# Spike squares earlier on ScalarE, a reordered setup, and a drain that counts spikes on VectorE

**Profiler page.** How to read it: one execution, slowest core, us unless ns; L and a number is a source line. 1 busy time by engine, 2 the same in 40 slices (tenths; PEclk the granted TensorE clock), 3 DMA queues, 4 the chain that set the end, 5 groups by cost and what they waited for, 6 DMA issues and landing times.

```text
span 585.6 us, 7905 instructions
## 1 busy us (share of the span) xinstructions
PE 490.4 (84%) x2282; PEld 321.8 (55%) x2282; DVE 527.5 (90%) x844; ACT 351.3 (60%) x806; POOL 386.6 (66%) x204
## 2 busy tenths in 40 slices
PE   2683677459998999979898989889997989698995
PEld 2351235226576556746575657455674667366774
DVE  6799999999899889998999799989999799992647
ACT  4643233344656876688667775777659644664442
POOL 1148977686748786796769685868589677763011
PEclk9977567868989899989898999999899999899999
DMA  7495487448565549465854658563944597400102
GB/s 257 125 225 138 143 213 198 125 128 198 135 183 141 142 120 269 110 174 132 237 160 127 181 159 218 152 173 99 245 117 123 138 249 200 127 19 0 36 1 73
DMA packets 54779, 87.64 MB, mean 150 GB/s; under 512 B 5456, under 2 KB 19408, under 8 KB 54736
## 3 DMA queue, kind: packets, MB, share of 16 engines
q1 hardware_dynamic: 54160, 87.12, 55.8%
q10 hardware_dynamic: 576, 0.03, 0.1%
HBM read 78.74 MB, written 8.39 MB: 149 GB/s over the span
## 4 chain that ended last, share of the span: by engine, by line
PE 55%; POOL 12%; DVE 11%; issue 11%; ACT 9%; DMA 1%; ACTq 0%; DVEq 0%; POOLq 0%
PE p_c L404 13%; PE p_c L374 10%; POOL prod L1236 9%; PE p_a L308 8%; PE p_y L352 6%; DVE state L983 5%; PE p_c L365 4%; PE p_a L329 3%; ACT sign L698 2%; PE p_y L347 2%; POOL x1t L1252 2%; DVE p_u L973 1%; PE p_u L524 1%; PE p_a L302 1%; POOL xt L1252 1%
## 5 line engine op out<-in xcount | busy, mean ns | idle before, releaser
L1236 POOL TENSOR_TENSOR prod<-state,qf 128x1024 f32<-128x1024 f32 x128 | 303.5, 2376 | 130.2 <-DVE state L983 76.6
L983 DVE TENSOR_TENSOR_SCAN state<-ret,p_u 128x512 f32<-128x512 f32 x256 | 309.0, 1208 | 0.0
L973 DVE TENSOR_TENSOR p_u<-vrep,p_k 128x512 f32<-128x512 f32 x256 | 171.1, 674 | 0.1
L374 PE MATMUL p_c<-wproj_sb,ht 128*128 128x256 f32 x448 | 101.8, 381 | 0.0
L404 PE MATMUL p_c<-x1t,wfc_s 128*128 128x512 f32 x336 | 88.2, 411 | 8.4 <-POOL x1t L1252 8.4
L308 PE MATMUL p_a<-xt,wqkv_s 128*128 128x512 f32 x276 | 87.7, 459 | 7.3 <-DVE wqkv_s L1051 3.0
L374 PEld LDWEIGHTS p_c<-wproj_sb,ht 128*128 128x128 f32 x448 | 83.6, 190 | 16.8 <-issue 5.0
L352 PE MATMUL p_y<-prod,summer 128*32 128x512 f32 x512 | 75.1, 663 | 11.2 <-POOL prod L1236 11.2
L308 PEld LDWEIGHTS p_a<-xt,wqkv_s 128*128 128x128 f32 x276 | 56.9, 217 | 49.7 <-issue 22.5
L404 PEld LDWEIGHTS p_c<-x1t,wfc_s 128*128 128x128 f32 x336 | 63.6, 193 | 26.1 <-POOL x1t L1252 10.8
L682 ACT ACTIVATE hr<-p_c 128x512 f32<-128x512 f32 x56 | 33.3, 595 | 25.9 <-PE p_c L404 24.2
(11 more groups left out here) (184 smaller groups left out, 595.5 us busy)
## 6 DMA issues: line engine op xcount, KB each, us to landing
vrep<-v_rows SPq DMA_DIRECT2D x256, 256.0 KB, 4.3
xa<-in_x SPq DMA_DIRECT2D x9, 512.0 KB, 5.8
v_rows<-vf SPq DMA_DIRECT2D x16, 256.0 KB, 2.1
x<-in_x SPq DMA_DIRECT2D x7, 512.0 KB, 6.9
out<-x SPq DMA_DIRECT2D x7, 512.0 KB, 3.3
ht<-in_w_fc SPq DMA_DIRECT2D x1, 1024.0 KB, 7.5
wproj_sb<-in_w_proj SPq DMA_DIRECT2D x1, 1024.0 KB, 10.2
state<-in_w_qkv SPq DMA_DIRECT2D x1, 512.0 KB, 5.9
```

The lines of the kernel that those rows point to most:

```text
L374: last = pe.matmul(p_c[(u + 1) % 2][:, 0:D], ht[:, f, tokens(u)], wproj_sb[:, f, :], start=(f == 0), stop=(f == FT - 1))
L973: v.tensor_tensor(p_u[n % NU][:, :], vrep[:, n % NV, :], p_k[:, :], ALU.mult).then_inc(S["hebb_done"], 1)
L983: v.tensor_tensor_scan(state[:, s % NS, i, :], ret[:, r:r + 1].broadcast_to([P, L]), p_u[n % NU][:, :], 0.0, ALU.mult, ALU.add).then_inc(S ...
L1236: p.tensor_tensor(prod[:, s % NZ, :, :], state[:, s % NS, :, :], qf[:, s // HS, :].unsqueeze(1).broadcast_to([P, 2, L]), ALU.mult).then_in ...
```

**Starting point.**

| what | before |
| --- | --- |
| median of 3 runs | 592.0 us |
| the profiled execution, its time and its span | 587.41 us, 585.6 us |
| busy share of the span: PE, DVE, ACT, POOL | 84%, 90%, 60%, 66% |
| 66 to 508 us (442 us): PE, DVE, ACT, POOL busy | 386.94, 423.06, 285.30, 331.63 us |
| mean granted clock of TensorE, 66 to 508 us | 0.93 |
| setup: first product of keys and values starts | 30.35 us |
| setup: column means of key and query weights on TensorE | 14.28 us, 3.48 us long |
| setup: table products on VectorE (coef, wblk, summer) | 24.64 to 27.02 us |
| drain: copy of the last attention sums starts | 536.02 us |
| drain: first up projection, first down projection start | 549.93, 562.85 us |
| drain: last down projection ends | 578.03 us |
| drain: last addition ends | 583.46 us |

**Reference program.**

```python
q, k, v = split_heads(layernorm(x) @ W_qkv.T)            # 16 heads of 16
k = (k - mean(k)) / sqrt(var(k) + 1e-5)
def step(F, qkv_t):                                      # a scan over the 512 tokens
    q_t, k_t, v_t = qkv_t
    F = retention * F + coef * einsum('bhd,bhe->bhde', v_t, k_t)
    return F, einsum('bhde,bhe->bhd', W_LTM + F, q_t)
x = x + layernorm(scan(step) @ W_o.T)
h = square(relu(layernorm(x) @ W_fc.T))
y = h @ W_proj.T
# five steps of a membrane: mem = 0.9*mem + y - reset; count mem > 1, divide by 5
x = x + layernorm(spike_count(y) / 5)
```

**Modification.** In the steady batches ScalarE takes the squares of the second pair of spike tiles in slot 10 instead of slot 12, and the deviation of that norm in slot 11, ahead of the first two hidden tiles. In the setup TensorE takes the column means of the raw key and query weights right after those of the value weights; VectorE centres by them first and by heads after; the key scale stands before the query projection, and the tables are built after slot one. In the last batch the first pair of up projections starts with the high parts of its input, GpSimd makes the low parts one slot earlier, VectorE does the last read, one down projection moves behind the output projection, and VectorE counts the last spikes by comparisons, with the unscaled count (hence a third epsilon) in place of signs and sums on TensorE. ScalarE scales and GpSimd adds three of the last four tiles.

```diff
             def key_scale(b, half):
                 pe.wait_ge(S["k_spread"], at(2 * b + half + 1))
-                pe.wait_ge(S["q_done"], at(2 * b + half + 1))
+                if b > 0 or half > 0: pe.wait_ge(S["q_done"], 2 * b + half + 1)
...
+                if b == LAST and m == HS - 1:
+                    pe.wait_ge(S["prod_done"], SLOTS * B - 1)
+                    pe.wait_ge(S["tail_prod"], 1)
+                else:
+                    pe.wait_ge(S["prod_done"], at(SLOTS * b + 2 * m + 2))
...
+            def up_first_pair(b):
+                for f in range(2):
+                    pe.wait_ge(S["relu_done"], at(FT * b + f - 1))
+                    if f == 1:
+                        pe.wait_ge(S["yf_done"], TILES * b)
+                    else:
+                        pe.wait_ge(S["spk_done"], 2 * (b - 1) + 1)
+                    for t in range(KT):
+                        pe.wait_ge(S["x1t_high"], KT * b + t + 1)
+                        for i in range(2):
+                            pe.matmul(p_c[(f + 1) % 2][:, :], wfc_s[:, i, t, f * P:(f + 1) * P], x1t[:, 0, t, :],
+                                      start=(t == i == 0), stop=False)
+                pe.wait_ge(S["x1t_low"], KT * (b + 1))
+                for f in range(2):
+                    for t in range(KT):
+                        last = pe.matmul(p_c[(f + 1) % 2][:, :], wfc_s[:, 0, t, f * P:(f + 1) * P], x1t[:, 1, t, :],
+                                         start=False, stop=(t == KT - 1))
+                    last.then_inc(S["up_done"], 1)
...
             column_means(p_u[0][:, 0:D], wqkv_raw[:, :, 2 * D:3 * D], "wv_mean")
+            pe.wait_ge(S["wkq_in"], 16)
+            column_means(p_u[1][:, 0:2 * D], wqkv_raw[:, :, 0:2 * D], "wkq_mean")
             pe.wait_ge(S["tables_in"], 32)
             turn_x(0, 0)
             turn_x(0, 1)
-            pe.wait_ge(S["centred"], KT)
-            column_means(p_u[1][:, 0:2 * D], wqkv_raw[:, :, 0:2 * D], "wkq_mean")
             pe.wait_ge(S["xt_low"], KT)
             pe.wait_ge(S["wv_low"], 1)
             project(0, 2 * D, "v_proj", p_c[0])
             pe.wait_ge(S["wk_low"], 1)
             project(0, D, "k_proj")
             key_variance(0, 0)
+            key_scale(0, 0)
             pe.wait_ge(S["wq_low"], 1)
             project(0, 0, "q_proj", p_c[1])
-            pe.wait_ge(S["k_dev"], 1)
-            key_scale(0, 0)
-            pe.wait_ge(S["tables_done"], 1)
...
                     if not after:
-                        if 10 <= s < 14:
+                        if s == 10: up_first_pair(b1)
+                        if 11 <= s < 14:
                             up(b1, 2 * (s - 10))
                             up(b1, 2 * (s - 10) + 1)
                         if s == 14:
                             count_last()
                             down(b1, 0, False)
-                        if s == 15: down(b1, 1, False)
...
-            def count_rest():
-                pe.wait_ge(S["rest_sign"], 1)
-                pe.wait_ge(S["sign_done"], 2 * LAST)
-                for j in range(STEPS):
-                    last = pe.matmul(p_c[0][:, :], ident_b[:, :], sign[:, 1, j, :, :], start=(j == 0),
-                                     stop=(j == STEPS - 1))
-                last.then_inc(S["count_done"], 1)
-
-            def tail_count(u):
-                pe.wait_ge(S["tail_sign_a"], u + 1)
-                pe.wait_ge(S["tail_sign_v"], u + 1)
-                pe.wait_ge(S["spk_done"], 2 * LAST)
-                for j in range(STEPS):
-                    last = pe.matmul(count_bank[u][:, 0:D], ident_b[:, :], sign[:, u // 2, j, u % 2, :],
-                                     start=(j == 0), stop=(j == STEPS - 1))
-                last.then_inc(S["tail_count"], 1)
 
             sums(LAST, 6)
             sums(LAST, 7)
             tail_out(0)
             tail_out(1)
+            down(LAST - 1, 1, False)
+            tail_turn(0)
             down(LAST - 1, 2, False)
-            tail_turn(0)
+            tail_turn(1)
             down(LAST - 1, 3, False)
-            tail_turn(1)
-            count_spikes(LAST - 1, 0)
             for f in range(FT):
                 tail_up(f)
-            count_rest()
-            tail_down(0)
-            tail_down(1)
-            tail_count(0)
-            tail_down(2)
-            tail_count(1)
-            tail_down(3)
-            tail_count(2)
-            tail_count(3)
+            for u in range(TILES):
+                tail_down(u)
...
             last.then_inc(S["wk_high"], 1)
-            copy(p_c[0][:, :], vf[:, 0, :], "v_proj", 1, "v_done")
             for t in range(KT):
                 last = nc.scalar.copy(heads_last(wqkv_s[:, 0, t, 0:D]), heads_first(wqkv_raw[:, t, 0:D]))
             last.then_inc(S["wq_high"], 1)
+            copy(p_c[0][:, :], vf[:, 0, :], "v_proj", 1, "v_done")
+            square_k(0, 0)
+            key_deviation(0, 0)
+            spread_k(0, 0)
             act.wait_ge(S["setup_ready"], 2)
             nc.scalar.activation(ret[:, :], goc[:, :], ACT.Exp, scale=-1.0)
             nc.scalar.activation(signm[:, :], marg[:, :], ACT.Tanh).then_inc(S["setup_exp"], 1)
-            square_k(0, 0)
-            key_deviation(0, 0)
             copy(p_c[1][:, :], qf[:, 0, :], "q_proj", 1, "q_done")
-            spread_k(0, 0)
...
                     if s == 10:
                         if after: copy_v(b, 0)
-                        if two_before and after: total_count(b2, 1)
-                        if before: hidden(b1, 0)
-                        if not after: hidden(b1, 1)
+                        if two_before and after:
+                            total_count(b2, 1)
+                            squares_count(b2, 1)
+                        if not after:
+                            hidden(b1, 0)
+                            hidden(b1, 1)
                     if s == 11:
                         if now: copy_y(g, 0)
                         if after: square_k(b, 0)
+                        if two_before and after: deviation(4, b2)
+                        if before and after: hidden(b1, 0)
+                        if after: key_deviation(b, 0)
                         if before and after: hidden(b1, 1)
-                        if after: key_deviation(b, 0)
                         if before: hidden(b1, 2)
                         if not after: hidden(b1, 3)
-                    if s == 12 and two_before and after:
-                        squares_count(b2, 1)
-                        deviation(4, b2)
...
-                        if s == 14: copy_yf(b1, 0)
-                        if s == 15:
-                            copy_yf(b1, 1)
-                            signs(b1, 0)
...
+            def tail_norm4(u):
+                act.wait_ge(S["tail_offset"], u + 1)
+                nc.scalar.activation(yf[:, u, :], yf[:, u, :], ACT.Identity, scale=rdev[1][:, u:u + 1],
+                                     bias=tail_nmr[:, u:u + 1]).then_inc(S["tail_norm4"], 1)
...
             copy_y(LAST, 1)
             deviation(4, LAST - 2)
+            tail_deviation(2, 0, 2, 1)
             norm4(LAST - 2)
-            tail_deviation(2, 0, 2, 1)
             tail_deviation(3, 0, 2, 1)
             tail_deviation(2, 2, 2, 2)
-            copy_yf(LAST - 1, 2)
+            copy_yf(LAST - 1, 1)
             tail_high(0)
             tail_deviation(3, 2, 2, 2)
+            copy_yf(LAST - 1, 2)
+            tail_high(1)
             copy_yf(LAST - 1, 3)
-            tail_high(1)
-            for n in range(2):
+            for n in range(FT):
                 tail_relu(n)
-            copy_count(LAST - 1, 0)
-            rest_signs()
-            for n in range(2, FT):
-                tail_relu(n)
-            copy_count(LAST - 1, 1)
             deviation(4, LAST - 1)
-            tail_signs(0)
             norm4(LAST - 1)
-            tail_signs(1)
-            tail_deviation(4, 0, 1, 1)
-            tail_signs(2)
-            tail_deviation(4, 1, 1, 2)
-            tail_signs(3)
-            tail_deviation(4, 2, 1, 3)
-            tail_deviation(4, 3, 1, 4)
+            for u in range(TILES):
+                tail_deviation(4, u, 1, u + 1)
+                if u < TILES - 1: tail_norm4(u)
...
+            dve.wait_ge(S["wkq_mean"], 1)
+            step(v.tensor_tensor(wqkv_raw[:, :, 0:2 * D], wqkv_raw[:, :, 0:2 * D],
+                                 p_u[1][:, 0:2 * D].unsqueeze(1).broadcast_to([P, KT, 2 * D]), ALU.subtract))
...
+            series(13, 11)
             low_weights(D, "wk_high", "wk_low")
+            series(9)
             low_weights(0, "wq_high", "wq_low")
-
+            series(7, 5, 3)
+            step(v.scalar_tensor_tensor(t2[:, :], t2[:, :], 1.0, t0[:, :], ALU.add, ALU.mult))
+            step(v.tensor_scalar(t2[:, :], t2[:, :], 2.0, None, ALU.mult))
+            step(v.scalar_tensor_tensor(sp_v[:, :], vn[:, :], 0.0, t2[:, :], ALU.max, ALU.add))
```

(164 more changed lines are left out.)

54 lines of the change are left out of this document (17 added, 37 removed).

**Forecast.** VectorE was taken to carry the kernel, busy 423 of 442 us from 66 to 508 us. Gains of 10 us (batches), 5 (drain) and 1 (setup), 16 us off 592.0, gave 576 us, 80% range 569 to 583.

**Effect.** The kernel now needs 2.9% less time.

The changed kernel takes 574.5 us (median of 4, 573.6 to 577.18); the kernel before, beside it, 592.29 us (589.03 to 594.12). The ratio is 0.9713 with a 95% interval of 0.9659 to 0.9767: it is 2.9% faster, 17.8 us by the medians. The two traces differ by less, 585.6 against 573.2 us or 12.4 us, because the profiled execution of before took 587.41 us, less than any of its four timed ones; the profiled one of after took 574.97. So 5.4 of the 17.8 us stand in no trace.

The account below looks back on a forecast made before the run.

Parts of the forecast that it names:

- The main cause: Steady batches: VectorE waits 15.3 us in 7 pieces for ScalarE's square root; this wait should vanish in five batches.
- not all of it would come back: Steady batches: normed keys also wait for TensorE's transposes of the key scale, so 2.0 of 2.8 us a batch, 10 us.
- The setup: Setup: keys normed 3.7 us sooner than 29.52 us, but 2.5 us of table products join VectorE's stream; 1 us gained.
- The drain: After the last batch: attention sums' copy freed from 3.17 us of signs, down projection moved, spike counts off TensorE; 5 us gained.
- The way to slower: Five steady batches: later hidden tiles hold back up projections, keys' scale comes 3 us later each, giving about 593 us.

**Why the prediction was right, and where it missed.**

The forecast was 576 us with a range of 569 to 583, and faster by over 1%; the kernel took 574.5 us where it had taken 592.3.

**The main cause was named, and the runs show it.** Before the change VectorE, the busiest engine, stood still 2.8 to 3.0 us in each of five batches, waiting for ScalarE's square root of the spike norm, which stood behind two hidden tiles. With ScalarE's order alone changed, the kernel took 581.4 us against 589.5 (ratio 0.9871), 8.1 us. With ScalarE's order left alone and VectorE asking for that value one slot later, it took 581.2 us (0.9874). Two different edits that share only the removed wait bring the same time, so the wait is the cause of that part, nearly half of the gain. With the old order put back into the changed kernel it took 586.5 us where the changed one takes 574.5.

**That not all of it would come back was right.** The prediction took 2.0 us of 2.8 a batch, 10 us in all, because the normed keys also wait for TensorE's transposes of the key scale. The traces give 9.1 us over five batches, and new waits of 0.7 to 0.9 us at just that place. In batches in which TensorE's output projection took 3.7 us the gain is 1.9 us (62.9 to 61.0 us a batch). What the prediction did not have is that the old wait also hid slow work of TensorE: an output projection of 5.2 to 5.4 us, at a lower granted clock, had cost 0.2 us in batches behind such a wait and costs 1.3 us now. The rest is not free to take by moving one projection: with one up projection moved behind those transposes the kernel took 583.6 us, as VectorE then waited 9.3 us for the first norm's deviation and 5.2 us for the keys' second half.

**The setup: mis-sized, and for a reason that the prediction did not have.** It counted 3.7 us earlier keys less 2.5 us for the table products in VectorE's stream, 1 us. In the traces of the two kernels the keys came 1.8 us earlier and VectorE spent 2.9 us on the tables, and at the third batch nothing was left; but up to 1.7 us of that is one multiplication of 2 numbers a partition that took 1.91 us instead of 0.17; it was stretched in two of eight traces, one with each setup. The kernel with the old setup put back took 579.7 us, 5.2 us more. Eight traces put the third batch's keys 2.8 us earlier in the mean with the new setup than with the old one (four each, 146.6 to 149.4 against 149.2 to 152.3 us), and the first keys vary from 29.5 to 33.1 us with the old, latest where TensorE's mean granted clock over the first 30 us was below 1.00 (0.92 and 0.88), and only from 27.4 to 27.7 with the new, at 0.79 to 0.83. So by these traces the term was nearer 2.8 us than 1. That it is the clock that the new order keeps out of the key path is read from them and was not tested, and the rest of the 5.2 us is open.

**The drain: the sum of 5 us was near, and the way there was not as told.** The traces of before and after differ by 3.6 us there. With the old drain put back the kernel took 579.6 us, 5.1 us more, but in the trace of that kernel the old drain took 61.6 us where it took 58.7 to 58.9 in three others, with a lower TensorE clock, so that the 5.1 is no proof of the 5. The prediction had the copy of the last attention sums freed from 3.17 us of signs, and that held: it starts 2.6 us behind the last scan instead of 9.4. TensorE's last down projection ends 44.5 us behind the last scan instead of 51.4, 6.9 us gained. But VectorE, which counts the spikes now, ends its last addition 8.7 us behind that projection where it had been 5.4. The prediction had 3.9 us a tile on VectorE against 3.6 on TensorE, and the later tiles took 3.56 us from one count to the next. It missed the first. In the trace of the changed kernel:

```profile
554.85 0.18 DVE L1114 BATCH_NORM_AGGREGATE moments<-stats 128x2 f32<-128x6 f32 x1
...
555.10 2.07 ACT L623 ACTIVATE spk<-spk,nmr,rdev 128x256 f32<-128x256 f32 x4 [2.13 <-POOL nmr L1292]
557.08 0.28 ACT L859 ACTIVATE dev<-moments,eps_sb 128x1 f32<-128x1 f32 x1
557.25 2.35 POOL L1248 TENSOR_TENSOR x<-x,spk 128x1024 f32<-128x1024 f32 x1 [2.19 <-ACT spk L623]
557.39 0.17 DVE L1121 RECIPROCAL rdev<-dev 128x1 f32<-128x1 f32 x1 [2.36 <-ACT dev L859]
557.59 2.02 DVE L1196 SCALAR_TENSOR_TENSOR tail_nmr<-moments,rdev 128x1 f32<-128x1 f32 x1
559.54 0.41 DVE L1187 TENSOR_SCALAR yf<-p_y 128x256 f32<-128x256 f32 x1
```

VectorE waits 2.36 us because the norm of the seventh batch, 2.07 us, stands ahead of the first tile's deviation on ScalarE, and then one product of a single column takes 2.02 us beside GpSimd's addition, where the same instruction takes 0.16 us for the next tile. The second count begins at 559.54, though its input was there at 555.5. All four traces with the new drain have both. That these 4 us would come back with the norm behind the deviation was not run.

**The way to slower did not come about.** The fear was that later hidden tiles would hold back TensorE's up projections by 3 us a batch. In one steady batch of the changed kernel the first hidden tile does start 2.6 us behind its up projection (383.04 to 385.64 us), but the up projection that waits for it starts at 386.54, directly behind the key variance that stands ahead of it on TensorE.

**That the total came so near is in part luck.** For ScalarE's order, the drain and the setup the prediction had 10, 5 and 1 us; the traces of the two kernels have 9.1, 3.6 and -0.2, 12.4 in all and not 16. The medians differ by 17.8 us, because the profiled execution of before was faster than any of the timed ones, and those 5.4 us no trace divides. Each part put back alone costs 12.0 us (ScalarE's order), 5.1 (the drain) and 5.2 (the setup) by the medians, which together is more than 17.8. These kernels were not timed side by side with the changed one; measured by what each gained on the kernel before beside it (592.3, 589.5 and 590.6 us on the three occasions), the costs are 14.8, 7.9 and 6.9 us. By either count the parts do not add up, so none of these prices is a term of the sum to better than some 3 us.

**What to carry to other kernels.**

Look for a small value that the busiest engine asks for at a fixed place: one square root on 4 columns cost 3 us a batch, and either making it sooner or asking for it later by one slot gave the same 8 us. Then ask what stands next behind that wait, as it bounds what comes back. Ask also what the wait has been hiding: while VectorE stood still for the square root, an output projection at a lower TensorE clock cost 0.2 us a batch, and with the wait gone it costs 1.3 us. And when a part is put back to price it, time it beside the kernel that it is compared with: here the same part came to 5.1 or 7.9 us, depending on what it was measured against.

**What the runs showed of the hardware.**

- TensorE's granted clock has two levels here. Behind idle times of 1.38 and 1.39 us in one execution the same 16 matmuls ran at 0.50 (1.2 GHz) in 6.73 us and at 1.00 (2.4 GHz) in 3.70 us, and one batch was 3 us longer than the other. The Trainium skill's page "TensorE: Matmul & The Clock Gate" (What's actually happening) says that the gate grants half or all of the clock, by how busy TensorE has been; the two levels agree with these rows, and that equal gaps can end in either was the surprise.
- Tiny VectorE instructions were stretched beside a GpSimd instruction that ran at the time. The multiplication of 128x2 numbers took 0.17 us in the six traces in which GpSimd was idle when it began. In the changed kernel's trace it took 1.91 us beside a GpSimd product of 2.39 us, and ends (81.71 us) where the product ends (81.69). First VectorE, then GpSimd:

```profile
79.80 1.91 DVE L931 TENSOR_SCALAR osum<-osum 128x2 f32<-128x2 f32 x1
...
79.30 2.39 POOL L1237 TENSOR_TENSOR prod<-state,qf 128x1024 f32<-128x1024 f32 x1 [0.33 <-DVE state L963]
```

- With the old setup put back into the changed kernel it took 2.74 us: it outlasted the product that was under way and ends (83.83 us) with the next GpSimd instruction (83.80). The one-column product of the drain, with both its inputs in SBUF, ends at 559.61 us beside an addition that ends at 559.60, and the reciprocal right ahead of it, with one input, took 0.17 us beside the same addition. The Trainium skill's page "SBUF — State Buffer" (Who interferes with whom) says that a VectorE instruction with two SBUF inputs contends with a GpSimd instruction that reads SBUF, and that in a two-port mode, which `tensor_scalar` can enter, whichever of the two engines issues first keeps the shared ports for its whole instruction while the other is blocked fully. These three cases agree with it, as GpSimd's instruction had begun first in each; that the multiplication ran in a two-port mode no row shows.
